# Turning the first cross attention's results by a third DMA transpose instead of by TensorE

### What is the reference?

```python
q = x @ Wq
k = context @ Wk
v = context @ Wv
...
sim = jnp.einsum('bhid,bhjd->bhij', q, k) * SCALE
attn = jax.nn.softmax(sim, axis=-1)
out = jnp.einsum('bhij,bhjd->bhid', attn, v)
out = out.transpose(0, 2, 1, 3).reshape(B, Nq, INNER_DIM)
return out @ Wo + bo
```

### What was edited?

`u` becomes bf16, with three blocks of 128 columns for each of two tiles in turn: the high part of features 0 to 127; the high part of features 128 to 191 followed by its low part; the low part of features 0 to 127. VectorE makes these straight from `pU` with three instructions. SyncE issues a DMA transpose of the 384 columns into `m.qu`, which takes the place of `quA` and `quB` (these stay as views of it). It is issued between the transposes of `ph` and `pl` of the tile two later. The two TensorE transposes, the PSUM tile `pV`, ScalarE's two evictions and VectorE's two low-part evictions of each tile go away. In the last tiles the order of `drain` changes a little.

```diff
-        u = sb("u", [P, D])
+        u = sb("u", [P, 2, 3 * P], BF16)
...
                         sp.dma_start_transpose(pth[:, k, :, :], ph[:, k, :]).then_inc(hi_in[k], 16)
+                        if not (first and t < LAG):
+                            turn_result(b * PAIRS + t - LAG)
                         sp.wait_ge(lo_done, 1 + k0 + t + 1)
                         sp.sem_inc(sp_passed, 1)
                         sp.dma_start_transpose(ptl[:, k, :, :], pl[:, k, :]).then_inc(lo_in[k], 16)
                         load_ahead(b, t, last)
 
+                def turn_result(v):
+
+                    sp.wait_ge(u_done, 1 + (v + 1) * 2)
+                    sp.sem_inc(sp_passed, 1)
+                    sp.dma_start_transpose(m.qu[:, :, v // PAIRS, v % PAIRS, :], u[:, v % 2, :]).then_inc(u_in[v % 2], 16)
...
+                for v in range(LASTS - LAG, LASTS):
+                    turn_result(v)
...
-                    def turn_result(t):
-                        pe.wait_ge(u_done, 1 + (k0 + t + 1) * 2)
-                        pe.wait_ge(ulo_done, 1 + (k0 + t) * 2)
-                        for n in range(2):
-                            pe.transpose(pV[:, n, :], u[:, P * n:P * n + P], m.ident[:, :]).then_inc(ut_done, 1)
-
                     for t in range(T2):
 
                         for half in range(2):
                             scores(t, half)
                         if least <= t - LAG:
                             values(t - LAG)
-                        if t >= least + LAG + 1:
-                            turn_result(t - LAG - 1)
                     if last:
-                        drain(values, turn_result)
+                        drain(values)
...
-                    pe.wait_ge(uhi_done, 1 + (LASTS - PAIRS + p + 1) * 2)
-                    pe.wait_ge(ulo_done, 1 + (LASTS - PAIRS + p + 1) * 2)
+                    pe.wait_ge(u_in[p % 2], ((LASTS - PAIRS + p) // 2 + 1) * 16)
...
                     values(T2 - 2)
-                    turn_result(T2 - 3)
-                    heads_out(2)
-                    project_out(1)
-                    turn_result(T2 - 2)
-                    heads_out(3)
-                    project_out(2)
+                    for p in range(2, 4):
+                        heads_out(p)
+                        project_out(p - 1)
                     values(T2 - 1)
-                    heads_out(4)
-                    project_out(3)
-                    turn_result(T2 - 1)
-                    for p in range(5, PAIRS):
+                    for p in range(4, PAIRS):
                         heads_out(p)
                         project_out(p - 1)
                     project_out(PAIRS - 1)
...
-                    def evict(v):
-
-                        par, p = v // PAIRS, v % PAIRS
-                        for n in range(2):
-                            act.wait_ge(ut_done, 1 + (k0 + v + 1) * 2)
-                            o = m.quB[:, bass.ds(b + par, 1), p, :] if n else m.quA[:, 0, bass.ds(b + par, 1), p, :]
-                            act.activation(o.rearrange("p o r -> p (o r)"), pV[:, n, :], ACT.Copy).then_inc(uhi_done, 1)
...
-                        dve.wait_ge(ut_done, 1 + (k0 + v) * 2)
-                        dve.tensor_scalar(u[:, 0:DC], pU[:, 0:DC], rinv[:, r:r + 1], None, ALU.mult).then_inc(u_done, 1)
-                        dve.tensor_scalar(u[:, DC:D], pU[:, P:DC], rinv[:, r:r + 1], None, ALU.mult).then_inc(u_done, 1)
-
-                    def evict_low(v):
-
-                        par, p = v // PAIRS, v % PAIRS
-                        ah, al = (m.quA[:, n, bass.ds(b + par, 1), p, :].rearrange("p o r -> p (o r)") for n in (0, 1))
-                        bb = m.quB[64:128, bass.ds(b + par, 1), p, :].rearrange("p o r -> p (o r)")
-                        dve.wait_ge(uhi_done, 1 + (k0 + v + 1) * 2)
-                        dve.tensor_tensor(al, pV[:, 0, :], ah, ALU.subtract).then_inc(ulo_done, 1)
-                        dve.tensor_tensor(bb, pV[64:128, 1, :], bb, ALU.subtract).then_inc(ulo_done, 1)
+                        if k0 + v >= 2:
+                            dve.wait_ge(u_in[v % 2], (k0 + v) // 2 * 16)
+                        n = v % 2
+                        dve.tensor_scalar(u[:, n, 0:DC], pU[:, 0:DC], rinv[:, r:r + 1], None, ALU.mult).then_inc(u_hi, 1)
+                        dve.wait_ge(u_hi, 1 + k0 + v + 1)
+                        dve.scalar_tensor_tensor(u[:, n, DC:2 * P], pU[:, P:DC], rinv[:, r:r + 1], u[:, n, P:DC],
+                                                 ALU.mult, ALU.subtract).then_inc(u_done, 1)
+                        dve.scalar_tensor_tensor(u[:, n, 2 * P:3 * P], pU[:, 0:P], rinv[:, r:r + 1], u[:, n, 0:P],
+                                                 ALU.mult, ALU.subtract).then_inc(u_done, 1)
...
-            m.quA = sb2("quA", [P, 2, B, PAIRS, P], BF16)
-            m.quB = sb2("quB", [P, B, PAIRS, P], BF16)
+            m.qu = sb2("qu", [P, 3, B, PAIRS, P], BF16)
+            m.quA, m.quB = m.qu[:, 0:3:2, :, :, :], m.qu[:, 1, :, :, :]
```

More of the change, by code:

```diff
@@ L356, in l0x_attention @@
         pU = ps("pU", [P, BANK])
-        pV = ps("pV", [P, 4, P])
         pO = ps("pO", [P, 2, BANK])
@@ L364, in l0x_attention @@
         (s_done, exp_done, hi_done, lo_done, av_done, mx_done, nmax_done, rinv_done, padded,
-         u_done, ut_done, uhi_done, ulo_done) = (sem("a0_" + n) for n in (
+         u_hi, u_done) = (sem("a0_" + n) for n in (
              "s_done", "exp_done", "hi_done", "lo_done", "av_done", "mx_done", "nmax_done", "rinv_done", "padded",
-             "u_done", "ut_done", "uhi_done", "ulo_done"))
-        hi_in, lo_in = ([sem(f"a0_{n}_in{k}") for k in range(2)] for n in ("hi", "lo"))
+             "u_hi", "u_done"))
+        hi_in, lo_in, u_in = ([sem(f"a0_{n}_in{k}") for k in range(2)] for n in ("hi", "lo", "u"))
         split = c0.split
@@ L470, in _ @@
             def _(pe):
-                for s in (s_done, av_done, ut_done):
+                for s in (s_done, av_done):
                     pe.sem_inc(s, 1)
@@ L576, in project_out, with drain @@
                             mm.then_inc(x_mm, 1)
-                def drain(values, turn_result):
+                def drain(values):
                     heads_out(0)
@@ L603, in _ @@
             def _(act):
-                for s in (exp_done, hi_done, uhi_done):
+                for s in (exp_done, hi_done):
                     act.sem_inc(s, 1)
@@ L631, in body @@
                         act.activation(ph[:, k, 0:M0], prob[:, k, :], ACT.Copy).then_inc(hi_done, 1)
-                        if t >= least + LAG + 1:
-                            evict(t - LAG - 1)
                     if last:
-                        for p, v in ((0, None), (1, T2 - 3), (2, T2 - 2), (3, None), (4, T2 - 1), (5, None), (6, None), (7, None)):
+                        for p in range(PAIRS):
                             heads_high(p)
-                            if v is not None:
-                                evict(v)
                 def heads_high(p):
@@ L650, in _ @@
             def _(dve):
-                for s in (mx_done, nmax_done, rinv_done, u_done, ulo_done):
+                for s in (mx_done, nmax_done, rinv_done, u_hi, u_done):
                     dve.sem_inc(s, 1)
@@ L693, in body @@
                             normalize(t - LAG)
-                        if t >= least + LAG + 1:
-                            evict_low(t - LAG - 1)
                     if last:
[L697 to L707, removed]
+                        for p in range(PAIRS):
                             heads_low(p)
+                            if p in (1, 3):
+                                normalize(T2 - 2 + p // 2)
                 def heads_low(p):
```

### What did one profiled run look like?

How to read it: one execution, slowest core, us unless ns; L and a number is a source line. 1 busy time by engine, 2 the same in 40 slices (tenths; PEclk the granted TensorE clock), 3 DMA queues, 4 the chain that set the end, 5 groups by cost and what they waited for, 6 DMA issues and landing times. The chain is left out here.

```text
span 1061.5 us, 24969 instructions
## 1 busy us (share of the span) xinstructions
PE 977.0 (92%) x10077; PEld 689.8 (65%) x10077; DVE 644.7 (61%) x1408; ACT 583.4 (55%) x917; POOL 648.5 (61%) x368
## 2 busy tenths in 40 slices
PE   6779999999999999999998887899999999998987
PEld 2247777777777777777557554566666666776564
DVE  4635555555555555553576666677777787865676
ACT  4545555555555555553452525666776776642656
POOL 4247777777778686873131834679878878774000
PEclk9899999999999999999998999999999999999999
DMA  9169999989999999683500219644354352302000
GB/s 322 62 118 178 174 177 172 178 174 172 175 174 184 178 168 170 128 127 57 174 2 2 63 34 213 172 126 116 81 130 122 71 133 56 86 3 85 1 2 20
DMA packets 243841, 126.87 MB, mean 120 GB/s; under 512 B 223200, under 2 KB 224752, under 8 KB 242544
## 3 DMA queue, kind: packets, MB, share of 16 engines
q1 hardware_dynamic: 243728, 125.29, 56.2%
HBM read 48.94 MB, written 0.52 MB: 47 GB/s over the span
## 5 line engine op out<-in xcount | busy, mean ns | idle before, releaser
L433 POOL TENSOR_TENSOR pl<-prob,ph 128x1604 bf16<-128x1604 f32 x64 | 206.7, 3229 | 117.4 <-ACT ph L631 117.4
L1420 POOL TENSOR_TENSOR x_low<-x_prob 128x1024 bf16<-128x1024 f32 (+1 forms) x128 | 198.9, 1575 | 69.9 <-ACT x_prob L1620 66.4
L624 ACT ACTIVATE prob<-pS,nmax 128x1604 f32<-128x1604 f32 x64 | 102.3, 1598 | 200.7 <-DVE nmax L690 200.7
L526 PE MATMUL pU<-ctx_nh,pth 128*128 128x192 bf16 (+1 forms) x832 | 204.8, 246 | 0.0
L526 PE MATMUL pU<-ctx_nh,ptl 128*128 128x192 bf16 (+1 forms) x832 | 204.6, 246 | 0.0
L526 PE MATMUL pU<-ctx_nl,pth 128*128 128x192 bf16 (+1 forms) x832 | 204.5, 246 | 0.0
L498 PE MATMUL pS<-ctx_ah,quA 128*128 128x400 bf16 (+1 forms) x512 | 152.1, 338 | 9.5 <-ACT prob L624 6.1
L664 DVE TENSOR_REDUCE mx<-pS 128x1 f32<-128x802 f32 x128 | 127.2, 994 | 24.7 <-PE pS L506 13.4
L674 DVE TENSOR_SCALAR u<-pU,rinv 128x192 f32<-128x192 f32 x64 | 26.7, 418 | 145.8 <-PE pV L534 140.5
L631 ACT ACTIVATE ph<-prob 128x1604 bf16<-128x1604 f32 x64 | 98.6, 1540 | 5.9
L498 PEld LDWEIGHTS pS<-ctx_ah,quA 128*128 128x128 bf16 x512 | 50.3, 98 | 61.0 <-issue 23.2
(11 more groups left out here) (437 smaller groups left out, 2318.2 us busy)
## 6 DMA issues: line engine op xcount, KB each, us to landing
x_ks<-x_kh SPq DMA_DIRECT2D x128, 100.1 KB, 2.2
stN<-in_ctxn SPq DMA_DIRECT2D x24, 288.0 KB, 3.6
x_ks<-x_kl SPq DMA_DIRECT2D x64, 100.1 KB, 2.2
x_stA<-in_ctxT SPq DMA_DIRECT2D x8, 800.5 KB, 5.7
x_stB<-in_ctxT SPq DMA_DIRECT2D x16, 400.2 KB, 7.5
stA<-in_ctxT SPq DMA_DIRECT2D x8, 400.5 KB, 4.2
stA<-in_ctxT SPq DMA_DIRECT2D x8, 400.0 KB, 4.1
stN<-in_ctxn SPq DMA_DIRECT2D x8, 384.0 KB, 4.0
```

The lines of the kernel that those rows point to most:

```text
L433: pool.tensor_tensor(pl[:, k, 0:M0], prob[:, k, :], ph[:, k, 0:M0], ALU.subtract).then_inc(lo_done, 1)
L526: mm = pe.matmul(pU[:, 0:DC], pr[0:w, k, n, :], cx[0:w, n, :], start=(n == 0 and a == 0), stop=(n == MC - 1 and a == 2))
L624: act.activation(prob[:, k, :].rearrange("p (n c) -> p n c", n=4), banks[:, :, 0:KW], ACT.Exp, bias=nmax[:, k:k + 1], scale=SCALE, accum_o ...
L1420: pool.tensor_tensor(low[:, k, chunks, :], prob[:, k, chunks, :], high_bits(k, chunks), ALU.subtract).then_inc(low_done, 1)
```

### How fast was the old version?

| | us |
|---|---|
| median of 3 runs | 1063.52 |
| the profiled execution's own time | 1063.65 |
| its span in the trace | 1061.5 |
| TensorE busy | 977.0 (92%) |
| VectorE busy | 644.7 (61%) |
| ScalarE busy | 583.4 (55%) |
| GpSimd busy | 648.5 (61%) |
| q1, the DMA queue that SyncE issues to | 56.2% of 16 engines' span |

### What was predicted before the run?

The prediction took TensorE to bound the first cross attention, with the exponentials' loop limiting the gain to 0.07 us a tile. 64 x 0.07 = 4.5 us less, the third transpose hidden, gave 1059.0 us, range 1053 to 1077.

### What happened to the run time?

Change in run time: -0.73%.

The kernel after takes 1056.11 us (median of 6 runs, 1054.22 to 1059.02), the kernel before 1064.1 us (6 runs). The ratio is 0.9927, with a 95% interval of 0.9905 to 0.9948: 8.0 us faster. Against the forecast 4.5 us, the gain is nearly twice as large; the time lies inside the forecast range.

A forecast was written before the change was run, and what follows sets the result against it.

The forecast's parts named there:

- the forecast 4.5 us: First cross attention: the predicted total gain, 64 x 0.07 = 4.5 us less.
- TensorE bounds this stage: First cross attention, steady stretch: TensorE is busy all the time at full clock, one tile every 6.70 us.
- the work of VectorE and ScalarE lies beside it: First cross attention: the shorter VectorE and ScalarE work lies off the loop of scores, maxima and exponentials; no gain counted.
- The gain a tile was put at 0.07 us: First cross attention: removing TensorE's two transposes shortens each tile by about 0.07 us, over 64 tiles.
- so the loop of scores, maxima and exponentials becomes the limit after about 0.07 us: First cross attention: next scores also wait for exponentials, so only 0.07 us of a possible 0.1 to 0.2 is gained.
- The third transpose was to be hidden: First cross attention: three more blocks add 0.6 us of DMA work a tile, which should stay hidden.
- the queue has slack: DMA in first cross attention: low transposes land after 3.8 us with or without loads, so the share seems to hold slack.
- The strongest way to the other side: Tiles with loads need 7.03 us of DMA, 0.33 more; some 50 give 16.5 us, 1080 us; slower by over 0.3%: 0.30.

### Why the total was right and two of its terms were not

The kernel became 8.0 us faster, 1056.11 against 1064.1 us, where 1059.0 was forecast with a range of 1053 to 1077. That the time came inside the range was in part luck: the gain and the cost were both put too small, and the two errors partly cancelled. Without the cost that was overlooked the kernel takes 1050.26 us, below the range.

**The main cause: TensorE no longer turns the results.** With its two transposes a tile taken out alone, all evictions kept and no third DMA transpose added, the kernel took 1051.34 us, 13.2 us less, and the tile 6.51 us where it had been 6.70. That TensorE bounds this stage, and that the work of VectorE and ScalarE lies beside it, was right. Of this gain the third DMA transpose takes 5.8 us back, which leaves 7.4 us beside the measured 8.0.

**The gain a tile was put at 0.07 us, and it is 0.21.** The step that failed was "so the loop of scores, maxima and exponentials becomes the limit after about 0.07 us". It took the distance from ScalarE's next start (400.10) to the load of the score weights (400.17) as all the slack of the loop. But that load runs beside the second of the two transposes, and the first score matmul started only at 400.28, 1.96 us behind the start of the exponentials. In the kernel after it starts 1.74 us behind them, 0.04 us ahead of ScalarE's next start. So the loop had 0.22 us of slack, just what the two transposes took of TensorE's stream, and it let the tile shrink to 6.49 us. The trace of the kernel before had the right number: its first tiles, which have nothing to turn yet, are 6.49 us long.

**The third transpose was to be hidden, and it costs 5.8 us.** Without it the kernel after took 1050.26 us instead of 1056.11. The step that failed was to argue from low transposes that land 3.8 us behind their issue with or without loads that the queue has slack. That time starts at the issue and can't show a late one. SyncE issues the transposes of a tile one by one, 1.6 to 1.8 us each, and the load in 0.9 us; with a third they nearly fill the tile of 6.49 us. The low transpose is then issued 0.64 us behind its ready part instead of 0.1. In 10 tiles, most of them with a landing that is slow as well (4.68 us in their mean, against a median of 3.9), TensorE waits for it, 4.1 us in all. Such slow landings are as frequent in the kernel before, where TensorE never waits for one.

**The strongest way to the other side was 1080 us by the DMA engines' time, 0.33 us in each of 50 tiles; it did not happen.** It took the DMA share times the tile as time that a tile needs. The share did rise, from 0.96 to 1.03, but it reads 1.02 without a third transpose and 1.03 with only TensorE's transposes taken out, and up to 1.28 in a window of 1.9 us, so it is no share of a fixed capacity. The size of the third transpose mattered less than its being issued: with one block instead of three the kernel took 1053.94 us, a median between the two, but its long tiles lost the same 5.5 us. With the three blocks sent as three transposes it took 1197.18 us, the DMA share fell to 0.70, and SyncE issued nearly without a pause (8.46 of the 8.93 us of a tile).

**Where the third transpose stands is worth more than it costs.** Issued behind the low transpose, the kernel took 1070.21 us, slower than before. Between the high and the low one it uses the 3.2 us in which SyncE waits for GpSimd.

What stays open: with the context loads issued by ScalarE the kernel took 1074.55 us, because transposes landed later (4.6 us in the median against 3.9) although SyncE had 0.9 us less to issue. So the issues aren't the whole limit. The loads went out on another queue and earlier in the tile, and which of the two delayed the transposes was not isolated. The Trainium skill, "DMA: Bandwidth & Descriptors", section "Issuing engines are not separate DMA queues", says that DMAs of different engines run on the same 16 DMA engines and that issuing from several saves only the sequencer's time. The run agrees that nothing else is gained; it also lost 18 us against the kernel after. The same section calls that sequencer time usually small relative to the DMA; here it is 1.1 to 1.6 us even for one block that lands 2.2 to 3.6 us behind its issue, and the measurement decides. Issuing the third transpose from ScalarE was not tried: the same page of the Trainium skill, section "Silent corruption: two transposing streams in flight at once", says that transposes of two issuing engines in flight together can corrupt both results, and no run here shows it.

### What carries over to other kernels?

Look for tiles at the start or end of a loop that lack the work in question: the difference of their period to the steady one is the price of that work, with all its side effects (0.21 us a tile here). When slack is read from a weight load, look at when its matmul starts: the load may run beside earlier work. When a DMA is added to an engine that issues others, add up that engine's issue times over the period (here about 6.5 us in a tile of 6.49) beside the DMA share, and put the new issue where the engine waits anyway. A landing time measured from the issue says nothing of an issue that comes late; compare the issue with the moment at which its data was ready.

### What did the runs show of the hardware?

- A DMA transpose occupies SyncE for 1.10 us with one block of 128 columns at least, for 1.18 us with three and for 1.3 us with 13 blocks: nearly a fixed price at the least. Many take longer, up to 4.26 us with 13 blocks in the kernel with the third transpose last; what lengthens them was not isolated.
- The DMA share is no share of a fixed capacity: it read 1.03 from 200 to 300 us in the kernel after, and 1.28 in a window of 1.9 us with the loads issued by ScalarE.
- A wait of TensorE of 1.95 us was followed by a stretch at a granted clock of 0.50, and cost about as much again. Another wait of 1.95 us in the same kernel (up to 218.86 us) left the clock at 1.00, and so did one of 1.79 us in the kernel with the third transpose last.
- Two float32 transposes of 128 x 128 between bf16 matmuls held up TensorE's stream by 0.22 us, 0.11 us each, and the weight load of the next matmul ran beside the second.
